# Cross-attention: key chunks of the exponentials added on GpSimd, half of the output projection behind the next batch's first scores

## The edit

- GpSimd adds the two key chunks of the exponentials of a group (128 x 1024 elements out) into `both`, two buffers in turn; the matmuls with the ones then run once over that sum instead of once for each chunk. The exponentials that overwrite a group's slots wait for this addition as well as for the matmuls with the values (`av_mm`).
- `weigh` keeps the matmuls with the values, `weight_sums` has those with the ones and runs one or two groups later; the last one stands between the two halves of the key projection.
- The four groups have a bank each (4 to 7); the transposes of x go to banks 0 and 1, those of the maxima to bank 2.
- The second half of the output projection, with its residual, layer norm and row scale, moves into the next step, on TensorE behind the first four scores.
- The transpose of the maxima moves from within the first half of the output projection to ahead of it; the last pairs of maxima scores are made one projection earlier.
- There is one buffer of the context instead of two, and GpSimd makes its low half after the four additions instead of first in the step.

```diff
         bv = sb("bv", [P, KT])
-        bv_rows = sb("bv_rows", [P, KT, P])
         bo = sb("bo", [P, D])
         xr = [sb(f"xr{i}", [P, NC, D]) for i in range(2)]
-        cx = [sb(f"cx{i}", [P, CT, L]) for i in range(2)]
+        cx = sb("cx", [P, CT, L])
         cx_hi = sb("cx_hi", [P, CT, L], F32R)
...
         pt = sb("pt", [P, SLOTS, NC * L])
-        rec = sb("rec", [P, L])
+        both = [sb(f"both{i}", [P, GH, L]) for i in range(2)]
+        bv_rows = both[0][:, :, :].rearrange("p h n -> p (h n)")[:, 0:KT * P].rearrange("p (k n) -> p k n", k=KT)
         o = sb("o", [P, GROUPS, L])
...
             def load(b, par):
-                after(sp, cx_los, b, back=2)
-                sp.dma_start(cx[par][:, :, :], io["ctxt"][index(b)].rearrange("(k p) t -> p k t", p=P)).then_inc(cx_in[par], 16)
+                after(sp, cx_los, b, back=1)
+                sp.dma_start(cx[:, :, :], io["ctxt"][index(b)].rearrange("(k p) t -> p k t", p=P)).then_inc(cx_in[par], 16)
                 after(sp, x_bo, b, back=2)
...
         def _(pe):
-            for x in (xt_mm, k_mm, q_mm, v_mm, sm_mm, st_mm, pv_mm, mt_mm, wo_mm):
+            for x in (xt_mm, k_mm, q_mm, v_mm, sm_mm, st_mm, av_mm, pv_mm, mt_mm, wo_mm):
                 x.open(pe)
...
             def transpose_x(b, par):
...
 
-                    after(pe, vs, b, back=1)
+                    after(pe, exps, b, back=2)
+                    after(pe, q_los, b, back=1)
                     for k in (2 * j, 2 * j + 1):
                         for c in range(NC):
-                            last = pe.transpose(bank[6 + j][:, (k % 2) * L + c * P:(k % 2) * L + (c + 1) * P],
+                            last = pe.transpose(bank[j][:, (k % 2) * L + c * P:(k % 2) * L + (c + 1) * P],
                                                 xr[par][:, c, k * P:(k + 1) * P], ident[:, :])
...
             def project_keys(b, j):
                 after(pe, cx_los, b)
-                after(pe, outs, b, GROUPS - 1 + j, 2)
+                after(pe, outs, b, j + 1, 2)
                 after(pe, k_los, b, back=1)
...
             def project_values(b, c):
-                after(pe, xt_los, b)
+                after(pe, cx_los, b)
+                after(pe, outs, b, c + 3, 2)
+                after(pe, vs, b, back=1)
                 for k in range(CT):
...
 
-            def weigh(b, par, g):
+            def weigh(b, par, g, newest):
 
                 after(pe, exps, b, GH * (g + 1))
-                after(pe, vs, b)
+                after(pe, vs, newest)
                 if g >= 2:
-                    after(pe, outs, b, g - 1)
+                    after(pe, outs, b, g + 1, 1)
                 else:
-                    after(pe, y_s, b, 4, 1)
-                for left, lhs in ((0, v[par]), (L, None)):
-                    for c in range(NC):
-                        for j in range(GH):
-                            h = GH * g + j
-                            last = pe.matmul(bank[4 + g % 2][j * DH:(j + 1) * DH, left:left + L],
-                                             ones[:, :] if lhs is None else lhs[:, c, h * DH:(h + 1) * DH],
-                                             pt[:, h % SLOTS, c * L:(c + 1) * L], start=c == 0, stop=c == NC - 1)
+                    after(pe, y_s, b, 3 * g + 1, 1)
+                for c in range(NC):
+                    for j in range(GH):
+                        h = GH * g + j
+                        last = pe.matmul(bank[4 + g][j * DH:(j + 1) * DH, 0:L], v[par][:, c, h * DH:(h + 1) * DH],
+                                         pt[:, h % SLOTS, c * L:(c + 1) * L], start=c == 0, stop=c == NC - 1)
+                last.then_inc(av_mm.sem, 1)
+
+            def weight_sums(b, g):
+                after(pe, boths, b, g + 1)
+                for j in range(GH):
+                    last = pe.matmul(bank[4 + g][j * DH:(j + 1) * DH, L:2 * L], ones[:, :], both[g % 2][:, j, :], start=True, stop=True)
                 last.then_inc(pv_mm.sem, 1)
 
-            def transpose_max(b, newest):
+            def transpose_max(b):
                 after(pe, maxes, b)
-                after(pe, q_los, newest)
                 for c in range(NC):
-                    last = pe.transpose(bank[0][0:H2, c * P:(c + 1) * P], mx[:, c, :], ident[:, :])
+                    last = pe.transpose(bank[2][0:H2, c * P:(c + 1) * P], mx[:, c, :], ident[:, :])
                 last.then_inc(mt_mm.sem, 1)
 
-            def project_out(b, c, newest, ahead=0):
+            def project_out(b, c, newest):
                 after(pe, o_los, b)
...
                                       (w_o[0][:, k, :], w_o[1][:, k, :]), k == 0, k == KT - 1)
-                    if ahead and k == KT - 3:
-                        transpose_max(plus(b, 1), newest)
                 last.then_inc(wo_mm.sem, 1)
...
                 scores_for_max((0, 0), 0, h)
-            transpose_max((0, 0), (0, 1))
+            transpose_max((0, 0))
             pe.wait_ge(w_los, 5)
...
 
-            def step(b, par, ahead):
+            def step(b, par, ahead, behind):
                 nb, np_, mb_ = plus(b, 1), 1 - par, plus(b, 2)
...
                     scores(b, par, h, ahead)
+                if behind:
+                    project_out(plus(b, -1), 1, plus(b, 1) if ahead else b)
                 for g in range(1, GROUPS):
...
                         scores(b, par, g * GH + j, ahead)
-                    weigh(b, par, g - 1)
-                weigh(b, par, GROUPS - 1)
+                    weigh(b, par, g - 1, plus(b, 1) if ahead else b)
+                    if g > 1:
+                        weight_sums(b, g - 2)
+                weigh(b, par, GROUPS - 1, plus(b, 1) if ahead else b)
+                weight_sums(b, GROUPS - 2)
 
...
                         project_keys(mb_, j)
+                    if j == 0:
+                        weight_sums(b, GROUPS - 1)
                 maxes_of(2)
...
                     maxes_of(4 + 2 * c)
+                maxes_of(8)
                 for g in range(GROUPS):
...
                         project_queries(mb_, g)
-                    maxes_of(8 + 2 * g)
-                newest = plus(b, ahead)
-                project_out(b, 0, newest, ahead)
-                project_out(b, 1, newest)
-
-            batch_pairs(pe, step)
+                    if g < GROUPS - 1:
+                        maxes_of(10 + 2 * g)
+                if ahead:
+                    transpose_max(nb)
+                project_out(b, 0, plus(b, ahead))
+
+            steps(pe, step)
+            last_b = (B // 2 - 1, 1)
+            project_out(last_b, 1, last_b)
 
...
                     landed(act, max_in, plus(b, -1), (b[1] - 1) % 2, 2)
-                act.activation(m_hi[:, :], bank[0][0:H2, 0:L], ACT.Copy, scale=-1.0).then_inc(m_his.sem, 1)
+                act.activation(m_hi[:, :], bank[2][0:H2, 0:L], ACT.Copy, scale=-1.0).then_inc(m_his.sem, 1)
 
             def exponent(b, h):
...
                 if h % GH == 0:
-                    after(act, pv_mm, b, (g - 1) if g >= 2 else GROUPS + g - 1, 0 if g >= 2 else 1)
+                    after(act, av_mm, b, (g - 1) if g >= 2 else GROUPS + g - 1, 0 if g >= 2 else 1)
+                    after(act, boths, b, (g - 1) if g >= 2 else GROUPS + g - 1, 0 if g >= 2 else 1)
                 act.activation(pt[:, h % SLOTS, :], bank[h % GH][:, :], ACT.Exp, scale=SCALE).then_inc(exps.sem, 1)
...
                         context_high(mb_, par)
-                    if h == H2 - 3:
+                    if h == H2 - 1:
                         out_high(b, 0)
                 out_high(b, 1)
+                if ahead > 1:
+                    x_high(mb_)
                 out_high(b, 2)
                 if ahead > 1:
-                    x_high(mb_)
+                    high(mb_, par, k_mm, 4, bk, k_hi, k_his, kst_in)
                 out_high(b, GROUPS - 1)
                 if ahead > 1:
-                    high(mb_, par, k_mm, 4, bk, k_hi, k_his, kst_in)
                     for c in range(NC):
...
                     landed(dve, max_in, plus(b, -1), (b[1] - 1) % 2, 2)
-                dve.scalar_tensor_tensor(m_lo[:, :], bank[0][0:H2, 0:L], -1.0, m_hi[:, :].bitcast(F32), ALU.mult, ALU.subtract)\
+                dve.scalar_tensor_tensor(m_lo[:, :], bank[2][0:H2, 0:L], -1.0, m_hi[:, :].bitcast(F32), ALU.mult, ALU.subtract)\
                    .then_inc(m_los.sem, 1)
...
             def normalize(b, g):
-                bk_ = bank[4 + g % 2]
+                bk_ = bank[4 + g]
                 after(dve, pv_mm, b, g + 1)
                 after(dve, outs, b, g)
-                dve.reciprocal(rec[:, :], bk_[:, L:2 * L]).then_inc(recs.sem, 1)
+                after(dve, o_los, b, g + 1, 1)
+                dve.reciprocal(o[:, g, :], bk_[:, L:2 * L]).then_inc(recs.sem, 1)
                 after(dve, recs, b, g + 1)
-                after(dve, o_los, b, g + 1, 1)
-                dve.tensor_tensor(o[:, g, :], bk_[:, 0:L], rec[:, :], ALU.mult).then_inc(outs.sem, 1)
```

(60 more changed lines are left out.)

## The program it belongs to

```python
def _L0_xattn_ref(q, k, v, Wq, bq, Wk, bk, Wv, bv, Wo, bo):
    ...
    qh = (q @ Wq + bq).reshape(B, LQ, HEADS, D_K).transpose(0, 2, 1, 3)
    kh = (k @ Wk + bk).reshape(B, LKV, HEADS, D_K).transpose(0, 2, 1, 3)
    vh = (v @ Wv + bv).reshape(B, LKV, HEADS, D_K).transpose(0, 2, 1, 3)
    scores = jnp.einsum('bhqd,bhkd->bhqk', qh, kh) * scale
    attn = jax.nn.softmax(scores, axis=-1)
    out = jnp.einsum('bhqk,bhkd->bhqd', attn, vh)
    concat = out.transpose(0, 2, 1, 3).reshape(B, LQ, D_MODEL)
    return concat @ Wo + bo
...
x = _layernorm(x + _L0_xattn_ref(x, ctx_512, ctx_512, ...), axis=-1)
```

## Where the time went without the edit

| what | before |
|---|---|
| median of three runs | 1927.88 us |
| the profiled execution, its own time | 1929.35 us |
| its span in the trace | 1927.5 us |
| TensorE busy in the span | 1788.4 us (93%) |
| VectorE | 1158.9 us (60%) |
| ScalarE | 698.8 us (36%) |
| GpSimd | 468.6 us (24%) |
| TensorE busy, 1000 to 1200 us | 194.36 of 200 us |
| VectorE busy, the same stretch | 150.46 of 200 us |
| GpSimd busy, the same stretch | 41.91 of 200 us |
| mean granted clock of TensorE over the span | 0.968 |

### Profiler output for the unedited kernel

The page is one execution under the profiler, slowest core; times in us unless marked ns, Lnnn a source line. Parts: engine busy times, 40 slices in busy tenths (PEclk is TensorE's granted clock), DMA queues, the critical chain, the costliest instruction groups (busy, mean ns, idle before and its releaser), DMA issues. The chain is left out here.

```text
span 1927.5 us, 40124 instructions
## 1 busy us (share of the span) xinstructions
PE 1788.4 (93%) x14248; PEld 1489.0 (77%) x14248; DVE 1158.9 (60%) x2059; ACT 698.8 (36%) x1450; POOL 468.6 (24%) x552
## 2 busy tenths in 40 slices
PE   3999999999999997689999999999869999999998
PEld 2778888888888875567787777777558989889896
DVE  5576777777777764367777777777644233333323
ACT  6444445544444431434434434443331111111111
POOL 3234444444444331212312222221200000000000
PEclk8899999999999997889999999999879999999999
DMA  4111121111111110735455444544160110101010
GB/s 137 23 32 46 50 57 41 41 42 42 41 41 55 43 43 12 215 84 139 110 126 125 122 122 123 128 114 116 46 215 23 43 44 22 44 22 44 22 44 22
DMA packets 165801, 137.68 MB, mean 71 GB/s; under 512 B 65136, under 2 KB 135792, under 8 KB 165744
## 3 DMA queue, kind: packets, MB, share of 16 engines
q1 hardware_dynamic: 165744, 136.93, 25.8%
HBM read 57.70 MB, written 28.31 MB: 45 GB/s over the span
## 5 line engine op out<-in xcount | busy, mean ns | idle before, releaser
L92 PE MATMUL f_bank<-f_xt_hi,f_w 128*128 128x256 f32 x1024 | 292.3, 285 | 1.8 <-DVE f_xt_lo L2003 1.8
L94 PE MATMUL f_bank<-f_xt_hi,f_w 128*128 128x256 f32 x1024 | 290.2, 283 | 0.0
L93 PE MATMUL f_bank<-f_xt_lo,f_w 128*128 128x256 f32 x1024 | 288.6, 282 | 0.0
L2013 DVE TENSOR_SCALAR f_hq<-f_bank,f_b 128x256 fp8e4<-128x256 f32 x128 | 61.8, 483 | 253.0 <-ACT f_hq L1969 252.3
L1969 ACT ACTIVATE f_hq<-f_bank,f_b 128x256 fp8e4<-128x256 f32 x128 | 60.5, 473 | 402.6 <-PE f_bank L94 402.6
L92 PEld LDWEIGHTS f_bank<-f_xt_hi,f_w 128*128 128x128 f32 x1024 | 193.9, 189 | 3.9 <-issue 2.1
L93 PEld LDWEIGHTS f_bank<-f_xt_lo,f_w 128*128 128x128 f32 x1024 | 194.6, 190 | 0.4
L94 PEld LDWEIGHTS f_bank<-f_xt_hi,f_w 128*128 128x128 f32 x1024 | 192.6, 188 | 0.0
L1645 DVE TENSOR_REDUCE c_mx<-c_bank 128x2 f32<-128x512 f32 x256 | 164.9, 686 | 36.8 <-PE c_bank L1395 36.8
L1560 ACT ACTIVATE c_pt<-c_bank 128x512 f32<-128x512 f32 x256 | 132.2, 615 | 89.6 <-PE c_bank L1412 89.6
L1660 DVE RECIPROCAL c_rec<-c_bank 128x256 f32<-128x256 f32 x64 | 112.5, 1758 | 53.9 <-PE c_bank L1428 52.3
(11 more groups left out here) (225 smaller groups left out, 4514.7 us busy)
## 6 DMA issues: line engine op xcount, KB each, us to landing
c_kst<-c_k_hi SPq DMA_DIRECT2D x128, 128.0 KB, 2.3
c_qst<-c_q_hi SPq DMA_DIRECT2D x128, 128.0 KB, 3.4
d_xt<-in_xt SPq DMA_DIRECT2D x16, 518.0 KB, 4.5
d_xn<-in_x SPq DMA_DIRECT2D x16, 512.0 KB, 3.6
x_scratch<-d_xn SPq DMA_DIRECT2D x16, 512.0 KB, 2.8
c_xr<-x_scratch SPq DMA_DIRECT2D x16, 512.0 KB, 4.7
c_kst<-c_k_lo SPq DMA_DIRECT2D x64, 128.0 KB, 2.3
c_qst<-c_q_lo SPq DMA_DIRECT2D x64, 128.0 KB, 3.2
```

The source lines that it names most:

```text
L92: pe.matmul(out, lhi, rhi, start=first, stop=False)
L93: pe.matmul(out, lhi, rlo, start=False, stop=False)
L94: return pe.matmul(out, llo, rhi, start=False, stop=last)
L2013: dve.tensor_scalar(hq[:, par, m, :], bank[j % 4][:, L:2 * L], b1[:, m:m + 1], 0.0, ALU.add, ALU.max, saturate=False)\
```

## On the chip

Change in run time: +6.1%.

The changed kernel takes 2044.49 us (median of four runs, 2040.23 to 2049.07) against 1927.33 us beside it: 1.0608 of the time before, 95% interval 1.0583 to 1.0632. It is 117 us slower. The forecast was 2030 us.

The account below looks back on a forecast made before the run. The prediction took waits on GpSimd's queue and the less hidden maxima to lengthen each cross-layer step: after savings about 6.4 us lost per step, 16 times, 102 us, giving 2030 us, range 1980 to 2060.

Parts of the forecast that it names:

- the first part of a step: Scores and weighing in a cross-layer step: ends near 15.6 us instead of 12.9, as exponentials wait for GpSimd's sums.
- the fourth group: Last exponentials of the first part: wait for the second GpSimd sum until 12.1 us, then last about 2 us.
- the key projection waits: After the first part: ready near 17 us, it waits some 3 us for the context's low half, near 20.
- VectorE's last normalize between the maxima: Behind the first part: VectorE's last normalize moves between the maxima; no size given.
- the maxima's way to the scores: End of a step: maxima arrive about 3 us after their low half, half the projection hides it, some 2 us more waiting.
- its savings: TensorE, per step: about 1.9 us from half of the sums with the ones, some 0.8 us of exponential waits filled.
- The rival: GpSimd's sums stay off the path, TensorE alone sets the step: 2.5 us a step saved, about 1888 us; chance of faster 0.10.

## Review

### Why the prediction was right in direction and range, and which terms were off

The main cause: the four additions of key chunks on GpSimd, 2.37 us each, stand in an in-order queue between the row scale of the projection that was moved and the low half of the next context, and what waits for them is on the path. With the additions undone alone the kernel took 1984.9 us, 59.6 of the 117 us less. Most of that is the order of the queue: with the additions kept, but the row scale behind the first and the context's low half behind the third, it took 1999.6 us, 45 less. The two moves act on each other: with the additions kept and the half projection put back it took 1995.5 us, 49 less, so the shares of the two are no sum. The second cause is a detail of the change, the pairs of scores for the row maxima made one projection earlier: with that undone as well as the additions, it took 1942.6 us, 42 us less again. The last 14 us, to 1928, belong to the moved half projection and what else stayed.

Point by point:

- Forecast: the first part of a step (scores and weighing) grows from 12.9 to 15.6 us, because the first addition starts 7 us into it, behind the row scale of the moved projection. Measured: the addition started at 7.0 us, the third group of exponentials, which overwrites its input, at 9.4 (forecast 9.5), and the first part ended after 15.46 us. With the row scale put behind the first addition alone, the kernel took 2002.1 us, 42 less, and the first part 13.04 us. This term was right in mechanism and size; it is the largest single piece of the loss that one reordering gives back. Only the fourth group, at 11.9 us (forecast 12.1), was not held by the second addition alone: ScalarE had no idle time ahead of it.
- Forecast: the key projection waits some 3 us a step for the context's low half. The wait was there, 2.54 us, but its price was over-sized. With the low half made earlier the wait vanished and only 13 us came back, 0.8 us a step: TensorE then waited 1.76 us for VectorE's maxima instead. Together with the row scale's order it gave 2.5 us more than that order alone, which is within the spread of the runs. The wait stood in front of another one, and the prediction named VectorE's last normalize between the maxima without a price.
- Forecast: the maxima's way to the scores, no longer hidden by the whole projection, adds some 2 us a step. The wait is in the trace (2.42 us ahead of the scores), but from the transpose of the maxima to the next scores it took 5.26 us against 4.25 before, 1.0 more, and 4.23 with the order of the maxima undone and the projection still moved. So the longer tail goes with the order of the maxima and not with the move. What the move costs and gives otherwise: with the additions and the maxima's order both undone, what was left was 14 us in all, 0.9 a step. The move also fills waits in the first part: at the full clock 14.5 us with 2.8 us of projection inside, against 12.9 without, so some 1.2 us (forecast 0.8).
- Missed: the order of the maxima had no term. In the change TensorE waits for VectorE's maxima 0.52, 0.30, 0.39 and 0.30 us ahead of the first query projection and 0.86 ahead of the last. Undone alone it gave 30 us, undone with the additions gone 42.
- Missed: the granted clock of TensorE. It was 1.00 from 840 to 1300 us before and 0.96 after; the last section puts a price on it.
- The sum: the three added terms, 2.7, 3 and 2 us, make 7.7 a step, and the forecast went by 6.4 without saying which of its savings (1.9 and 0.8 us) it had taken off; with both off it would be 5.0 a step, near 2008 us.

So the sum came out within 15 us with one term too large (the context), one too large that went with the order of the maxima (the tail), two missing (the maxima's order, the clock), and savings taken off in part: that it came so near is luck in part. The direction rested on the queue of GpSimd, and that part was shown. The rival, additions off the path and 1888 us, was met by no order tried: the best of them with both moves took 1962.4.

With the row scale, the context's low half and the maxima's pairs all reordered and both moves kept, the kernel takes 1962.4 us, still 1.017 of before; with the additions undone and the maxima's order back 1942.6. So of the kernels tried, the additions on GpSimd never paid, although they take 32 recorded matmuls a step from TensorE. In a step of each of these two at the full clock, the first part is 1.6 us shorter with the additions (12.97 against 14.53 us), and the middle, from the transposes of x to the transpose of the maxima, 2.6 us longer (21.29 against 18.69). Why it is longer was read from these stretches, where VectorE's last normalize now stands between the maxima, and not isolated.

### What to carry to other kernels

Before moving work to an engine that looks idle (GpSimd was at 24%), write its queue down in order with the time at which each entry can start: what stands ahead of the new work, and what now stands behind it, decided more here than the 2.4 us of the work itself: reordering the queue gave back 45 of the 59.6 us that undoing the additions gave. A wait seen in a trace is worth its length only if no other wait stands behind it; here removing 2.5 us a step returned 0.8. Where two engines hand buffers to and fro (scores and their maxima, two banks), an order that puts two pairs in a row without other work between them makes each wait for the other.

### What the runs showed of the hardware

A VectorE instruction was stretched by GpSimd's additions. Two rows of the changed kernel, the same instruction (the last step of the layer norm, 128x512) without and with an addition running on GpSimd:

```profile
1006.97 0.55 DVE L1696 TENSOR_SCALAR c_x<-c_x,c_mv,c_rs 128x512 f32<-128x512 f32 x1 [1.21 <-POOL c_rs L1797]
...
1018.48 1.90 DVE L1696 TENSOR_SCALAR c_x<-c_x,c_mv,c_rs 128x512 f32<-128x512 f32 x1
```

The second ends at 1020.38, 0.3 us behind the end of the third addition (1013.05 + 7.05 = 1020.10). From 840 to 1300 us all of these took 0.52 to 0.55 us before the change, and 0.54 to 0.55 us with the additions undone. Whether the stretched ones cost time was not tried. The Trainium skill, "SBUF — State Buffer", section "Who interferes with whom", says that VectorE and GpSimd share a port pair as an exclusive lock, and that a VectorE `tensor_scalar` in a two-port mode which issues second blocks until the GpSimd instruction is done; the rows agree in that the long one ends 0.3 us behind the addition; which mode it ran in, no row shows.

One addition of 128x1024 took 2367 ns, against 1284 ns for the 128x512 addition beside it. The Trainium skill, "GPSIMD Engine Reference", section "Performance versus the Vector engine", has 4497 ns for an fp32 `tensor_tensor` add with N=2048; half of it, an estimate from that page of about 2250 ns, is 5% below the rows.

TensorE's granted clock fell behind some short waits and not behind others like them. In the changed kernel it was 1.00 up to the 2.54 us wait for the context and 0.66 on average in the 5.08 us behind it, which at levels of 2.4 and 1.2 GHz is a mixture of both; then it was 1.00 again. With the row scale put behind the first addition, two steps in a row, each with such a wait (2.55 and 2.54 us) and with as many recorded matmuls, differ (span us, then busy us of PE, PEld, DVE, ACT, POOL with counts, then granted clock, DMA share, GB/s):

```profile
1000.21:1041.00 40.79, 34.58 (x278) 27.16 (x278) 28.11 (x43) 15.99 (x34) 17.51 (x15) 1.00 0.44 111
1041.00:1084.23 43.23, 37.20 (x278) 29.31 (x278) 28.31 (x43) 16.00 (x34) 17.64 (x16) 0.92 0.41 103
```

The step at 0.92 took 2.44 us more. Before the change, with TensorE busy for 447.75 of the 460 us from 840 to 1300, the granted clock was 1.00 throughout; in the changed kernel, busy for 382.97, it was 0.96. By these two steps 0.04 of the clock is worth some 1.2 us a step, which in sixteen steps makes some 20 of the 117 us, an estimate. So part of what the waits cost was paid behind them, in matmuls at a lower clock.
